# Weight products of an attention and FFN layer: plain fp32 products in place of split operands in several fp32r passes

### Which function is being tuned?

```python
x = X
x = x + attn(layernorm(x), Wq, Wk, Wv, Wo)
x = x + ffn(layernorm(x), ln1_g, ln1_b, w1, b1, ln2_g, ln2_b, w2, b2)

# attn: 16 query heads and 4 key/value heads of 64; a query sees the keys 0..3
# and the last 64 keys up to itself
Q, K, V = x @ Wq, x @ Wk, x @ Wv          # 256 -> 1024, 256, 256
P = softmax(mask(Q @ K.T / 8)); Y = P @ V
return Y @ Wo                              # 1024 -> 256

# ffn: ternary(w) = clip(round(w / s), -1, 1) * s with s = mean(|w|)
h = layernorm(x) * ln1_g + ln1_b
h = gelu(h @ ternary(w1).T + b1)           # 256 -> 1024
h = layernorm(h) * ln2_g + ln2_b
return h @ ternary(w2).T + b2              # 1024 -> 256
```

### What does the change do?

Every product with weights is one call on plain fp32 operands. The copies that made the high parts are now the copies of the whole, on ScalarE or VectorE, and the subtractions that made the remainders are gone. The weights are used as they are loaded; Wq and Wo get their order of columns from the loads themselves. The masks of the attention are made at the start, while x is loaded, and the vectors of the FFN have buffers of their own and are loaded at the start.

```diff
-        wq_hi, wq_lo = (sb(f"wq_{s}", [P, KD, NH * HD], F32R) for s in ("hi", "lo"))
...
+        wq = sb("wq", [P, KD, NH * HD])
...
-        t1T = sb("t1T", [P, KD, HID], F32R)
-        t2T = sb("t2T", [P, KF, D], F32R)
...
+        t1T = sb("t1T", [P, KD, HID])
+        t2T = sb("t2T", [P, KF, D])
...
-            y_hi, y_lo = (sb(f"y_{s}", [P, REP, T], F32R, attn) for s in ("hi", "lo"))
+            y_all = sb("y_all", [P, REP, T], scope=attn)
...
-            xt_hi, xt_lo = (sb(f"xt_{s}", [P, KD, T], F32R, attn) for s in ("hi", "lo"))
+            xt = sb("xt", [P, KD, T], scope=attn)
...
+        PRE_AT = {4: [("X", 0, 1), ("X", 1, 1)], 5: [("K", 0, 1), ("Q", 0, 1)], 6: [("Q", 1, 1)],
+                  7: [("Q", 2, 1), ("V", 0, 1)], 8: [("Q", 3, 1), ("V", 1, 1)]}
...
+        def load_queries(eng, pair):
+
+            cols = slice(8 * HD * pair, 8 * HD * (pair + 1))
+            for k in range(KD):
+                for g in range(2):
+                    eng.dma_start(wq[:, k, cols].rearrange("p (j g d) -> p j g d", j=REP, g=2)[:, :, g],
+                                  Wq[k * P:(k + 1) * P, cols].rearrange("p (g j d) -> p j g d", j=REP, g=2)[:, :, g])\
+                       .then_inc(wq_loaded[pair], 16)
...
             sp.dma_start(x_all[:, 0:NQ, :], x_tiles[:, 0:NQ, :]).then_inc(x_loaded, 16)
+
+            sp.wait_ge(wq_loaded[0], 64)
+            load_queries(sp, 1)
...
+            act.dma_start(wk[:, :, :], Wk.rearrange("(k p) n -> p k n", p=P)).then_inc(wk_loaded, 16)
+            load_queries(act, 0)
+            act.dma_start(wv[:, :, :], Wv.rearrange("(k p) n -> p k n", p=P)).then_inc(wv_loaded, 16)
...
+                elif kind == "X":
+                    ins = act.activation(xt[:, i, :], ps[:, :], ACT.Copy)
+                elif kind == "F":
+                    ins = act.activation(fx[:, i, :], ps[:, 0:D], ACT.Copy)
...
-                if kind == "X":
-                    ins = dve.tensor_tensor(xt_lo[:, i, :], ps[:, :], xt_hi[:, i, :].bitcast(F32), ALU.subtract)
-                elif kind == "K":
+                dve.wait_ge(job_mm, jobs_made(phase, b, job))
+                if kind == "K":
...
-            def y_lo_part(b, d):
-                dve.wait_ge(y_hi_done, at(b, ROUNDS, 2 + d + 1))
+            def y_part(b, d):
+                dve.wait_ge(y_mm, at(b, ROUNDS, 2 + d + 1))
                 for toks, cols in output_columns(2 * d):
-                    last = dve.tensor_tensor(by_queries(y_lo, toks), by_rows(cols), by_queries(y_hi, toks).bitcast(F32),
-                                             ALU.subtract)
+                    last = dve.tensor_copy(by_queries(y_all, toks), by_rows(cols))
                 last.then_inc(y_free, 1)
...
             def body(phase, b):
+                if phase == PRE:
+                    build_masks()
                 for d in range(ROUNDS):
...
                     if phase == PRE and d == 1:
-                        build_masks()
+                        join_masks()
...
-                    if phase == PRE and d == 3:
-                        weight_lo_part(0)
-                    if phase == PRE and d == 4:
-                        weight_lo_part(1)
-                        weight_lo_part(2)
...
-            def transposed_lo(n, t):
+            def transposed(n, t):
                 if active(n, t):
                     for h in range(2):
-                        dve.wait_ge(th_hi, n * 8 + (2 * t + h + 1))
-                        dve.tensor_tensor(ht_lo[:, 512 * h:512 * h + 512], ps_th[h][:, :],
-                                          ht_hi[:, 512 * h:512 * h + 512].bitcast(F32), ALU.subtract)\
-                            .then_inc(th_free, 1)
+                        dve.wait_ge(th_mm, n * 8 + (2 * t + h + 1))
+                        dve.tensor_copy(ht[:, 512 * h:512 * h + 512], ps_th[h][:, :]).then_inc(th_free, 1)
...
-            def split_matmul(dst, terms):
+            def product(dst, terms):
+
                 n = len(terms)
-                for i, (s_hi, s_lo, m_hi, m_lo) in enumerate(terms):
-                    pe.matmul(dst, s_hi, m_hi, start=(i == 0), stop=False)
-                    pe.matmul(dst, s_hi, m_lo, start=False, stop=False)
-                    last = pe.matmul(dst, s_lo, m_hi, start=False, stop=(i == n - 1))
+                for i, (stationary, moving) in enumerate(terms):
+                    last = pe.matmul(dst, stationary, moving, start=(i == 0), stop=(i == n - 1))
                 return last
...
                 elif kind == "Q":
-                    if i == 0:
-                        pe.wait_ge(*taken_out(b, job_offset(phase, ("X", KD - 1, 1))))
-                    last = split_matmul(ps[:, :],
-                                        [(wq_hi[:, k, i * P:(i + 1) * P], wq_lo[:, k, i * P:(i + 1) * P],
-                                          xt_hi[:, k, :], xt_lo[:, k, :]) for k in range(KD)])
+                    last = product(ps[:, :], [(wq[:, k, i * P:(i + 1) * P], xt[:, k, :]) for k in range(KD)])
...
-                    last = split_matmul(ps[:, 0:D], [(y_hi[:, j, toks], y_lo[:, j, toks], wo_hi[:, REP * pair + j, :],
-                                                      wo_lo[:, REP * pair + j, :]) for j in range(REP)])
+                    last = product(ps[:, 0:D], [(y_all[:, j, toks], wo[:, REP * pair + j, :]) for j in range(REP)])
...
-            def ternary_matmul(dst, terms, first=True, final=True):
-
-                n = len(terms)
-                for i, (a_hi, a_lo, w) in enumerate(terms):
-                    pe.matmul(dst, a_hi, w, start=(first and i == 0), stop=False)
-                    last = pe.matmul(dst, a_lo, w, start=False, stop=(final and i == n - 1))
-                return last
-
...
                     for h in range(2):
-                        last = ternary_matmul(ps_z[t % 2][:, 512 * h:512 * h + 512],
-                                              [(fx_hi[:, t % 2, i * P:(i + 1) * P], fx_lo[:, t % 2, i * P:(i + 1) * P],
-                                                t1T[:, i, 512 * h:512 * h + 512]) for i in range(KD)])
+                        last = product(ps_z[t % 2][:, 512 * h:512 * h + 512],
+                                       [(fx[:, t % 2, i * P:(i + 1) * P], t1T[:, i, 512 * h:512 * h + 512])
+                                        for i in range(KD)])
```

More of the change, by code:

```diff
@@ L7 @@
 F32 = mybir.dt.float32
-F32R = mybir.dt.float32r
 ALU = mybir.AluOpType
@@ L76, in layer_kernel @@
         x_all = sb("x_all", [P, NT, D])
-        wq_hi, wq_lo = (sb(f"wq_{s}", [P, KD, NH * HD], F32R) for s in ("hi", "lo"))
-        wk_hi, wk_lo = (sb(f"wk_{s}", [P, KD, NKV * HD], F32R) for s in ("hi", "lo"))
-        wv_hi, wv_lo = (sb(f"wv_{s}", [P, KD, NKV * HD], F32R) for s in ("hi", "lo"))
-        wo_hi, wo_lo = (sb(f"wo_{s}", [P, KO, D], F32R) for s in ("hi", "lo"))
+        wq = sb("wq", [P, KD, NH * HD])
+        wk = sb("wk", [P, KD, NKV * HD])
+        wv = sb("wv", [P, KD, NKV * HD])
+        wo = sb("wo", [P, KO, D])
         w_raw = [sb(f"w_raw{i}", [P, KF * D]) for i in range(2)]
-        t1T = sb("t1T", [P, KD, HID], F32R)
-        t2T = sb("t2T", [P, KF, D], F32R)
+        t1T = sb("t1T", [P, KD, HID])
+        t2T = sb("t2T", [P, KF, D])
         xn = sb("xn", [P, NQ, D])
-        bias1 = xn[:, :, :].rearrange("p n d -> p (n d)")
+        bias1 = sb("bias1", [P, HID])
+        gain1 = sb("gain1", [P, D])
+        gain2 = sb("gain2", [P, HID])
+        h_square = sb("h_square", [P, HID])
+        f_xm = sb("f_xm", [P, 2, D])
+        fx = sb("fx", [P, 2, D])
         bias2 = sb("bias2", [P, D])
@@ L165, in layer_kernel @@
         f_xb = probs[:, 0, :, :, :].rearrange("p s j c -> p (s j c)").rearrange("p (t d) -> p t d", d=D)
-        ht_hi, ht_lo = (y[:, 0:2, :].rearrange("p j t -> p (j t)") for y in (y_hi, y_lo))
+        ht = y_all[:, 0:2, :].rearrange("p j t -> p (j t)")
         f_out = pt[:, :, :].rearrange("p a (b d) -> p (a b) d", d=D)
@@ L183, in layer_kernel @@
         x_loaded = sem("x_loaded")
-        aw_loaded = [sem(f"aw_loaded{i}") for i in range(4)]
+        wk_loaded = sem("wk_loaded")
+        wq_loaded = [sem(f"wq_loaded{i}") for i in range(2)]
+        wv_loaded = sem("wv_loaded")
+        wo_loaded = sem("wo_loaded")
         w_loaded = [sem(f"w_loaded{i}") for i in range(2)]
@@ L295, in layer_kernel @@
         LAST_WRITER = (1, 4, 6, 8)
+        PRE_AT = {4: [("X", 0, 1), ("X", 1, 1)], 5: [("K", 0, 1), ("Q", 0, 1)], 6: [("Q", 1, 1)],
+                  7: [("Q", 2, 1), ("V", 0, 1)], 8: [("Q", 3, 1), ("V", 1, 1)]}
         ORDER = [j for d in range(ROUNDS) for j in JOBS_AT[d]]
-        HI_ORDER = [j for j in ORDER if j[0] in "XF"]
-        ACT_JOBS = [j for j in ORDER if j[0] == "Q" and j[1] not in (3, 7) or j[0] == "T"]
-        JOBS, HIS = sum(j[2] < 2 for j in ORDER), sum(j[2] < 2 for j in HI_ORDER)
+        PRE_ORDER = [j for d in PRE_AT for j in PRE_AT[d]]
+        ACT_JOBS = [j for j in ORDER if j[0] == "Q" and j[1] not in (3, 7) or j[0] in "XTF"]
```

(131 more changed lines are left out.)

45 lines of the change are left out of this document (3 added, 42 removed).

### What did one profiled run look like?

How to read it: one execution, slowest core, us unless ns; L and a number is a source line. 1 busy time by engine, 2 the same in 40 slices (tenths; PEclk the granted TensorE clock), 3 DMA queues, 4 the chain that set the end, 5 groups by cost and what they waited for, 6 DMA issues and landing times.

```text
span 657.4 us, 16799 instructions
## 1 busy us (share of the span) xinstructions
PE 617.6 (94%) x4860; PEld 521.8 (79%) x4860; DVE 472.1 (72%) x2315; ACT 502.3 (76%) x1610; POOL 305.4 (46%) x350
## 2 busy tenths in 40 slices
PE   1878999999999999999999999999998999999996
PEld 1656787888878878888887878878777999999995
DVE  5468778757766775776776687666657888888884
ACT  3276867877786787777779678668787999999994
POOL 1133335244343343334343342545336877878773
PEclk9998999999999999999999999999999999999999
DMA  7144201000000100100010010003000000000010
GB/s 200 36 125 167 80 7 46 8 5 27 22 0 15 38 0 5 33 16 4 17 33 0 5 37 12 6 19 105 2 1 8 25 31 24 24 32 24 24 34 32
DMA packets 23601, 21.87 MB, mean 33 GB/s; under 512 B 4928, under 2 KB 22800, under 8 KB 23568
## 3 DMA queue, kind: packets, MB, share of 16 engines
q1 hardware_dynamic: 21664, 18.85, 9.4%
q10 hardware_dynamic: 1904, 2.62, 1.4%
HBM read 10.23 MB, written 4.19 MB: 22 GB/s over the span
## 4 chain that ended last, share of the span: by engine, by line
PE 54%; ACT 21%; DVE 13%; issue 10%; DVEq 1%; DMA 1%; POOL 0%; ACTq 0%
ACT probs L645 15%; PE ps_job L1106 7%; PE ps_job L1108 6%; PE ps_job L1107 6%; PE ps_o L1241 5%; PE ps_o L1242 5%; PE ps_y L1155 4%; PE ps_z L1241 4%; PE ps_z L1242 4%; PE ps_th L1252 4%; PE ps_pt L1136 4%; PE ps_score L1125 4%; DVE xn L910 3%; ACT y_hi L667 2%; DVE probs L870 1%
## 5 line engine op out<-in xcount | busy, mean ns | idle before, releaser
L645 ACT ACTIVATE probs<-probs,neg_max 120x128 f32<-120x128 f32 (+3 forms) x544 | 207.0, 383 | 114.6 <-DVE neg_max L870 114.4
L547 POOL TENSOR_TENSOR probs<-probs,row_rec 120x512 f32<-120x512 f32 (+1 forms) x144 | 134.5, 955 | 279.0 <-DVE row_rec L881 279.0
L645 ACT ACTIVATION_READ_ACCUMULATOR probs<-probs,neg_max 120x1 f32 (+2 forms) x544 | 102.9, 189 | 0.0
L870 DVE CUSTOM_DVE_ANT_0 probs<-ps_score,mask_block 120x128 f32<-120x128 f32 (+1 forms) x416 | 92.5, 281 | 6.5 <-issue 6.3
L574 POOL TENSOR_TENSOR q<-w_raw,gain 128x1024 f32<-128x1024 f32 x32 | 77.3, 2414 | 38.9 <-ACT w_raw L705 38.9
L1155 PE MATMUL ps_y<-pt,v_all 128*64 128x240 f32 (+3 forms) x576 | 71.3, 368 | 12.0 <-ACT pt L657 5.8
L1106 PE MATMUL ps_job<-wo_hi,y_hi 128*128 128x256 f32 x256 | 78.2, 306 | 0.3 <-DVE x_all L847 0.3
L1125 PE MATMUL ps_score<-kb,q 64*120 64x128 f32 (+3 forms) x1088 | 77.6, 281 | 0.8 <-DVE neg_max L870 0.5
L1125 PEld LDWEIGHTS ps_score<-kb,q 64*120 64x120 f32 (+2 forms) x1088 | 64.3, 180 | 15.9 <-issue 9.7
L1108 PE MATMUL ps_job<-wo_hi,y_lo 128*128 128x256 f32 x256 | 72.3, 282 | 0.0
L1107 PE MATMUL ps_job<-wo_lo,y_hi 128*128 128x256 f32 x256 | 72.2, 282 | 0.0
(11 more groups left out here) (144 smaller groups left out, 1488.6 us busy)
## 6 DMA issues: line engine op xcount, KB each, us to landing
x_all<-in_L_attn_X_dram SPq DMA_DIRECT2D x8, 512.0 KB, 3.6
out_dram<-pt SPq DMA_DIRECT2D x32, 128.0 KB, 1.7
w_raw<-in_L_ffn_w_dram SPq DMA_DIRECT2D x2, 1024.0 KB, 5.9
v_all<-v_st SPq DMA_DIRECT2D x16, 112.0 KB
st_wq<-in_L_attn_Wq_dram ACTq DMA_DIRECT2D x1, 1024.0 KB, 8.3
st_wo<-in_L_attn_Wo_dram ACTq DMA_DIRECT2D x4, 256.0 KB, 10.5
v_all<-v_st SPq DMA_DIRECT2D x16, 64.0 KB
v_all<-v_all SPq DMA_DIRECT2D x56, 4.0 KB
```

Of the source, the lines that this page charges most:

```text
L547: pool.tensor_tensor(p, p, row_rec[0:un.rows, un.slot, 0:2 * un.groups].unsqueeze(2) .to_broadcast([un.rows, 2 * un.groups, un.keys]), ALU ...
L645: last = act.activation(p, p, ACT.Exp, scale=-1.0, bias=neg_max[0:un.rows, un.slot, 2 * r + g:2 * r + g + 1], accum_out=row_sum[0:un.rows, ...
L870: last = dve.tensor_tensor_reduce(probs[0:un.rows, u // 2 % 3, un.slot, group, 0:un.keys], ps_score[g][0:un.rows, col:col + un.keys], mask ...
```

### What were the times without the change?

| of the profiled execution | |
| --- | --- |
| time | 659.23 us |
| span in the trace | 657.4 us |
| TensorE matmuls | 617.6 us (94%), 4860 |
| TensorE weight loads | 521.8 us (79%), 4860 |
| ScalarE | 502.3 us (76%) |
| VectorE | 472.1 us (72%) |
| GpSimd | 305.4 us (46%) |
| TensorE on the chain that ended last | 54% |

### What did the forecast say?

The prediction took TensorE to set the pace wherever the change acts. To 659.5 us it added 152 us for dearer products in ring and FFN and took off 11 us (start, idle time): about 800 us, range 786 to 812 us.

### Faster or slower?

Change in run time: +19.7%.

The kernel after takes 789.27 us (median of 4 runs, 788.91 to 790.34) against 659.35 us (659.19 to 659.64) for the kernel before on the same chip: a ratio of 1.1973, 95% interval 1.1952 to 1.1993. It is slower by 129.9 us. The range of 786 to 812 us holds the time, 3.3 us above its lower end; the forecast value, 800 us, was 10.7 us too high.

A forecast was written before the change was run, and what follows sets the result against it.

The forecast's parts named there:

- The cost of one product: On TensorE, a plain fp32 product costs 0.86 us with 512 columns and 0.43 us with 256.
- The sum in the FFN: FFN products: 4 each 0.40 us dearer and 8 each 0.195 us, 3.15 us a tile, 101 us for 32 tiles.
- The sum in the ring: Attention ring: 20 products each 0.17 us dearer and 40 each 0.075 us, 6.4 us a batch, 51 us for 8.
- The absorbed part: First and last batches and the tail: idle time of TensorE absorbs, as an estimate, 6 us of the added time.
- the gain from the copies and subtractions: Work gone from ScalarE and VectorE: gives nothing in steady state, about 5 us at the start.
- The other side: Products with ordinary weights run at fp32r distances: ring falls 75 us, FFN unchanged, about 578 us; chance of faster 0.02.

### Why was the prediction right in direction and range, and 11 us too high?

**The main cause.** TensorE sets the pace of this kernel almost everywhere, and a plain fp32 product costs it more time than the fp32r passes that it replaces. With the same copies and loads as the kernel after, but the old number of fp32r passes, the kernel took 643.96 us in place of 789.27 us: the form of the products costs 145.3 us. The FFN bears 99.2 us of it (690.04 us with the FFN alone in two passes) and the attention 46.0 us (743.24 us with the attention alone in three passes). The two parts were measured apart, and their sum, 145.2 us, agrees. The rest of the change gives 15.4 us back (643.96 against 659.35 us; against the kernel before run beside it, at 661.1 us, it is 17.1 us). 145.3 - 15.4 is the measured 129.9 us.

**The cost of one product: right.** The prediction took it from a few bias products that were plain fp32 in the kernel before: two records each, starting 0.43 us apart with 512 columns and 0.216 us with 256. In the kernel after, the eight records of the hidden layer take 3.44 us from their start to that of the next operation, and the sixteen of the result 3.45 us: 0.43 and 0.216 us each. So a product costs 0.86 us in place of 0.69 us (three passes) or 0.46 us (two passes) with 512 columns. The Trainium skill, "FP8 and Floating Point Precision", section "TensorE Precision Notes", says that true FP32 takes four passes through the array, the products of high and low halves in all four pairings. The trace is near this: 0.86 us is 3.7 times the 0.23 us of an fp32r pass, and it shows as two records, not four. Going from three passes to "one call" is thus going up, and from two passes, in the FFN, far up.

**The sum in the FFN: right.** 3.15 us more for a tile was forecast; 4.86 became 7.98 us, 3.12 us more. Of this 2.96 us are the two groups of products (1.51 and 1.45 us); the other 0.16 us stand in the two sets of transposes behind them, each of which takes 0.08 us longer until the next operation starts.

**The sum in the ring: slightly high.** 6.4 us a batch was forecast for the products; 6.16 us was measured, between the period of 61.54 us and that of 55.38 us with three passes. Counted from the start of each group to the start of the next operation, over three batches of either trace, the products of a batch take 36.3 us in plain fp32 and 30.7 us in three passes, 5.6 us more. That is less than 6.4, as the forecast took distances from within a group and a group of passes loses more at its start: twelve passes of an output projection take 1.55 us on average where 12 x 0.118 is 1.42, and eight plain records take 1.82 us where 8 x 0.216 is 1.73. Most of the rest is again in transposes: those of the probabilities go from 6.4 to 7.0 us a batch.

**The absorbed part: smaller than forecast.** Eight batches at 6.16 us are 49.3 us, and the attention gave 46.0. Near the start TensorE idles anyway, and some of the longer products costs nothing there: 40 products with 512 columns and 48 with 256 stand before the transposes of the third batch's x, about 10 us more in plain fp32 as an estimate from the ring's sizes, and the kernel after (116.28 us) is 8.2 us behind the one with three passes in the attention alone (108.04 us). The FFN lost less, 99.2 of 32 x 3.12 = 99.8 us. The prediction had set 6 us aside for this; it was 3.9 us. So the forms came to 152 - 6 = 146 us in the forecast and to 149.1 - 3.9 = 145.2 us in the runs. That these agree within 1 us is in part luck: the sum was 2.9 us too high and the absorption 2.1 us too high, and they cancel.

**The step that failed: the gain from the copies and subtractions.** The prediction held that they lie off the path in steady state and give nothing there, and set only 5 us for the start. The runs show 15.4 us for all that is not product form, and these 10.4 us are nearly the whole error. Five moments of the kernel before and of the one with the old passes but the new copies and loads tell where:

| | before, us | old passes, new copies, us | gained so far |
| --- | --- | --- | --- |
| first projection starts | 19.11 | 13.03 | 6.1 |
| transposes of the third batch's x | 116.64 | 109.84 | 6.8 |
| those of the eighth batch | 396.87 | 386.71 | 10.2 |
| first product of the FFN | 484.11 | 471.57 | 12.5 |
| end of the span | 657.4 | 642.7 | 14.7 |

The start gives 6 us, near the forecast. The forecast's reason, the splits of the weights, is most of it: from the first transposes to the first projection it took 7.67 us before and 2.72 us now. The other 1.1 us lie ahead of the transposes, where the masks are built: with the masks built late again the first transposes started 1.3 us later. At the third batch the gain is held down by a single wait of TensorE, 1.96 us for a DMA into v_all; the kernel with three passes in the attention alone, without that wait, was there at 108.04 us.

The steady ring gives 0.67 us a batch: TensorE was busy for 59.43 of 60 us, and the missing 0.57 us was mostly waiting for ScalarE to empty the transposed probabilities, 2.0 of the 3.4 us that five batches gained. ScalarE was late there by little. With its part of the splits gone, and the copy of the attention output left to VectorE alone, TensorE shows no wait in those five batches; which of the two did it was not tried. The prediction used this very figure, 59.43 of 60 us, and read the missing 1% as nothing. The last batch and the FFN's first and last tiles give 4.5 us more. Part of that are TensorE's waits for VectorE's copy in front of the result products (3.2 us in three waits before, 1.5 us with the new copies); how the rest divides was not tried.

**The other side did not come.** The strongest way to a faster kernel was that ordinary weights would run at the distances of fp32r and the bias products were slow because of their broadcast operand. The 1536 records of Wo, Wq and the two FFN products in the kernel after last 380 to 387 ns on average with 256 columns and 593 to 601 ns with 512; the bias products took 379 and 592 ns before.

### What carries over to other kernels?

Where TensorE sets the pace, count its time by the distance between starts of each form, not by calls: one plain fp32 product with 512 columns cost 0.86 us where three fp32r passes cost 0.69 us and two cost 0.46 us. The kernel's own trace often holds a few products of the new form already, here the bias products, and they gave the cost to within a per cent. A second engine's work that seems off the path is worth its share of the bottleneck's last idle per cent: here 0.67 us in each batch of 56 us. With the start and the last stages it came to 15.4 us in all, a gain that was measured with the old form of the products and so does not need the new one.

### What was unexpected on the chip?

The first projection is slow, whatever its form. In the kernel after the four records of the first K job take 16.71 - 13.17 = 3.54 us, 0.885 us apart, while the eight behind them take 0.43 us each. In the kernel before, fp32r passes of the first projection start at 19.67, 20.10 and 20.53 us, 0.43 us apart in place of 0.23. In both kernels TensorE had mostly waited before this; yet the windows give a granted clock of 1.00 for 10 to 20 us.

A later stretch of the kernel before tells what this is. TensorE had waited for 1.86 us up to 48.66 us, and soon after the granted clock reads 0.50; the passes of a Q job there are again 0.43 us apart. The window and the passes:

```profile
51.00:52.00 1.00, 1.00 (x4) 0.77 (x3) 1.00 (x14) 0.83 (x5) 0.02 (x1) 0.50 0.07 18
```

```profile
50.02 0.63 PE L1107 MATMUL ps_job<-xt_lo,wq_hi 128*128 128x512 f32 x1
50.45 0.63 PE L1108 MATMUL ps_job<-xt_hi,wq_lo 128*128 128x512 f32 x1
...
51.30 0.63 PE L1107 MATMUL ps_job<-xt_lo,wq_hi 128*128 128x512 f32 x1
```

So the first projections run at the pace of the lower level, and the 1.00 of their window is not a reading: the trace of the kernel after has no clock record before 16.69 us, that of the kernel before none before 22.56 us, and at these moments the distances halve. The Trainium skill, "TensorE: Matmul & The Clock Gate", section "What's actually happening", says that the array's clock has two levels, 1.2 GHz when it has been idle and 2.4 GHz when busy; the factor of two between the distances agrees with it. On the first projection it costs the kernel after about 1.8 us.

TensorE's weight loads stay hidden in either form: they are busy for 523.9 us with 4380 records and for 521.8 us with 4860, though a load of 190 ns stands before a 256-column record that starts only 216 ns after the one before it.
